# Causal zeros of the first attention: minima on the probabilities (DVE) for mask products (TensorE)

## The reference, cut to what the change touches

Layer 0 is adaptive layer norm, a causal attention with ALiBi bias and 16 heads of 16 dimensions, and a gated feed-forward; layer 1 (window attention, routed experts) is not touched. There are 4 batches of 512 tokens, with 256 features.

## Time and profile before

| quantity | value |
|---|---|
| median of 3 runs | 1125.75 us (1124.83 to 1126.79) |
| the profiled execution: time / span | 1125.26 us / 1123.5 us |
| TensorE busy | 1015.9 us (90%) |
| DVE busy | 571.8 us (51%) |
| ScalarE busy | 369.2 us (33%) |
| GpSimd busy | 157.0 us (14%) |
| exponentials, L565 | 64, mean 1235 ns, 75.2 us busy; 39.5 us idle before them, released by L1360 |
| mask products, L1360 | 256, mean 224 ns, 47.7 us busy |
| from the start of one of L1360 to the next score product's, L1358, in mid-stream | 0.05 to 0.06 us |
| issue of the last `in_const` load on SyncE's queue | 7.77 us, for 0.43 us |
| issue of the load of the rest of `wmod[0]`, 1 MB | 4.34 us, landed 10.5 us later |

### The profile page before, as it was taken

One profiled execution on the slowest core, in us unless ns is written; L12 is line 12 of the kernel. 1 busy time (PEld: TensorE's weight loads), 2 busy tenths in 40 slices (PEclk: granted clock), 3 DMA queues, 4 the chain that ended last, 5 costly groups with the idle time before them and its releaser, 6 DMA issues.

```text
span 1123.5 us, 16047 instructions
## 1 busy us (share of the span) xinstructions
PE 1015.9 (90%) x5671; PEld 716.3 (64%) x5672; DVE 571.8 (51%) x1258; ACT 369.2 (33%) x667; POOL 157.0 (14%) x142
## 2 busy tenths in 40 slices
PE   6869999999999969798999999999988999999990
PEld 4535665566566548577777877787777556566650
DVE  4644773574377235356456646654664452223324
ACT  2235306513530633354335334542542211111110
POOL 2042101200210000130031003102200023000015
PEclk9689999999999989899999999899999999999995
DMA  9731300300030032000000000000120921111105
GB/s 276 223 98 47 85 1 2 88 24 2 10 102 0 3 138 87 9 1 1 1 1 19 0 0 0 19 0 0 35 97 1 379 92 58 42 47 47 40 34 149
DMA packets 44776, 63.48 MB, mean 56 GB/s; under 512 B 6994, under 2 KB 37586, under 8 KB 44222
## 3 DMA queue, kind: packets, MB, share of 16 engines
q1 hardware_dynamic: 42100, 55.78, 15.4%
q0 software_dynamic: 2640, 7.21, 2.0%
HBM read 38.38 MB, written 11.82 MB: 45 GB/s over the span
## 4 chain that ended last, share of the span: by engine, by line
PE 51%; issue 25%; DVE 10%; ACT 7%; POOL 4%; DMA 2%; SPq 1%; POOLq 0%; DVEq 0%; ACTq 0%
PE ps L1531 8%; PE ps L1691 7%; PE ps L1250 7%; PE ps L1604 5%; PE ps L1263 4%; PE ps L1708 4%; PE ps L1596 3%; ACT arena L668 2%; PE ps L1336 2%; PE ps L1358 2%; DVE ssq L983 2%; DVE arena L992 2%; ACT arena L565 2%; PE ps L1544 2%; ACT arena L644 1%
## 5 line engine op out<-in xcount | busy, mean ns | idle before, releaser
L857 DVE TENSOR_REDUCE small<-ps 128x1 f32<-128x512 f32 (+3 forms) x256 | 115.4, 485 | 40.5 <-PE ps L1320 37.5
L1531 PE MATMUL ps<-arena_parts,gates_bc_parts 128*128 128x512 f32 x384 | 109.1, 406 | 4.2 <-DVE arena L992 3.7
L565 ACT ACTIVATE arena<-ps 128x1280 f32<-128x1280 f32 x64 | 75.2, 1235 | 39.6 <-PE ps L1360 39.5
L477 POOL TENSOR_TENSOR rnorm<-ssq,minus_half 128x8 f32<-128x8 f32 x32 | 52.7, 1646 | 242.3 <-DVE ssq L986 242.3
L1531 PEld LDWEIGHTS ps<-arena_parts,gates_bc_parts 128*128 128x128 f32 x384 | 69.0, 188 | 24.0 <-DVE arena L992 9.3
L1691 PE MATMUL ps<-arena,gates_bc 128*128 x184 | 82.9, 593 | 0.5 <-ACT gates_bc L714 0.5
L1318 PE MATMUL ps<-arena 99*128 99x512 bf16 (+3 forms) x256 | 75.0, 328 | 7.0 <-DVE small L857 7.0
L668 ACT ACTIVATE arena<-ps,nmax 128x192 f32<-128x192 f32 (+1 forms) x128 | 50.2, 403 | 93.7 <-DVE nmax L970 93.7
L1250 PE MATMUL ps<-arena_parts,gates_bc_parts 128*128 128x512 f32 x240 | 76.9, 412 | 0.0
L765 DVE SCALAR_TENSOR_TENSOR utmp<-ps,gates_bc 128x256 f32<-128x256 f32 x48 | 20.2, 421 | 105.1 <-PE ps L1604 72.2
L1358 PE MATMUL ps<-arena 102*128 102x512 bf16 (+3 forms) x256 | 57.6, 309 | 12.7 <-DMA arena<-arena 6.6
(11 more groups left out here) (192 smaller groups left out, 1895.8 us busy)
## 6 DMA issues: line engine op xcount, KB each, us to landing
arena<-arena SPq DMA_DIRECT2D x96, 128.0 KB, 2.4
arena<-in_gu SPq DMA_DIRECT2D x8, 1024.0 KB, 14.0
WA<-in_dn SPq DMA_DIRECT2D x8, 512.0 KB, 12.3
routed_rows<-arena SPq DMA_DIRECT2D x23, 128.0 KB, 1.8
gates_bc<-routed_rows SPq DMA_DIRECT2D x23, 128.0 KB, 2.0
routed_out<-gates_bc POOLq DMA_DIRECT2D x23, 128.0 KB, 2.0
x_all<-in_x SPq DMA_DIRECT2D x4, 512.0 KB, 11.6
arena<-in_wkv SPq DMA_DIRECT2D x1, 2048.0 KB
```

What stands on the lines that cost most here:

```text
L565: ac.activation(probs[:, h % 8, :], banks(3 * (h % 2), 3)[:, 0:KM], ACT.Exp, scale=float(D0) ** -0.5).then_inc(s["a_exp"], 1)
L857: v.reduce_max(rowmax[:, NT * h + qt:NT * h + qt + 1], ps[:, banks_of[u % len(banks_of)], 0:(qt + 1) * P], AX_X)\
L1531: last = mm(ps[:, bank + half, :], h[:, c, t * P:(t + 1) * P], w[:, c, col + half * 512:col + half * 512 + 512], start=(i == 0), stop=(i = ...
```

```diff
+        assert o == 15360
         probs = ar(o, 8 * KM).rearrange("p (h n) -> p h n", h=8); o += 8 * KM
...
             v.memset(rowmax, 0.0).then_inc(s["q_ones"], 1)
+
+            dve.wait_ge(s["in_const"], 16 * 6)
+            v.tensor_scalar(maskk[:, :], maskk[:, :], 0.0, 3.0e38, ALU.is_ge, ALU.mult).then_inc(s["q_ones"], 1)
             dve.wait_ge(s["q_ones"], 2)
             dve.wait_ge(s["in_x0"], 16)
             ln_stats(0, 0)
...
             def a_core(b, more):
-                for n in range(4):
-                    if more and n == 2:
-                        ln_apply(2 * b + 1, (b + 1) * NT)
+
+                def causal(*heads):
+                    for h in heads:
+                        dve.wait_ge(s["a_exp"], H0 * b + h + 1)
+                        at = 15360 + KM * (h % 8)
+                        three = ar(at, 3 * S).rearrange("p (k n) -> p k n", k=3)[:, :, 0:P]
+                        v.tensor_tensor(three, three, maskk[:, :].unsqueeze(1).to_broadcast([P, 3, P]), ALU.min)\
+                            .then_inc(s["a_keep"], 1)
+                        one = ar(at + KM_OFF[3], P)
+                        v.tensor_tensor(one, one, maskk[:, :], ALU.min).then_inc(s["a_keep"], 1)
+
+                def values_out(n):
                     dve.wait_ge(s["a_pv"], 4 * b + n + 1)
                     v.tensor_copy(oTs[:, n % 2, :], ps[:, 6, :]).then_inc(s["a_oT"], 1)
-                    if more and n == 0:
-                        ln_stats(2 * b + 1, (b + 1) * NT)
-                    if more and n == 3:
-                        resid_of(b + 1, 0)
+
+                def context(n):
                     dve.wait_ge(s["a_oTT"], 4 * b + n + 1)
...
+                dve.wait_ge(s["q_ones"], 3)
+                causal(0, 1, 2, 3, 4, 5)
+                values_out(0)
+                if more:
+                    ln_stats(2 * b + 1, (b + 1) * NT)
+                causal(6)
+                context(0)
+                causal(7, 8, 9)
+                values_out(1)
+                causal(10)
+                context(1)
+                causal(11)
+                if more:
+                    ln_apply(2 * b + 1, (b + 1) * NT)
+                causal(12, 13)
+                values_out(2)
+                causal(14)
+                context(2)
+                causal(15)
+                values_out(3)
+                if more:
+                    resid_of(b + 1, 0)
+                context(3)
                 if more:
                     resid_of(b + 1, 1)
...
                 def pv(n):
 
-                    pe.wait_ge(s["a_exp"], H0 * b + 4 * n + 4)
+                    pe.wait_ge(s["a_keep"], 2 * (H0 * b + 4 * n + 4))
...
-                        mm(sc[:, at:at + KM_W[kt]], kst[0:STACK, h, kt * P:(kt + 1) * P], qst[0:STACK, h, kt * P:S],
-                           start=True, stop=False)
-                        last = mm(sc[:, at:at + P], identb[:, :], maskk[:, :], start=False, stop=True)
+                        last = mm(sc[:, at:at + KM_W[kt]], kst[0:STACK, h, kt * P:(kt + 1) * P],
+                                  qst[0:STACK, h, kt * P:S], start=True, stop=True)
```

More of the change, by code:

```diff
@@ L280, in program @@
         size_ready gabo_done pre_pool preset ln_stats ln_mv ln_var ln_rstd xhat_ready a_xT a_h a_qk a_p1
-        a_r1 a_p2 a_p3 a_stack0 a_stack1 a_v a_vc a_s1 a_max a_mT a_m1 a_m2 a_m3 a_m4 a_mrow0 a_s2 a_exp
+        a_r1 a_p2 a_p3 a_stack0 a_stack1 a_v a_vc a_s1 a_max a_mT a_m1 a_m2 a_m3 a_m4 a_mrow0 a_s2 a_exp a_keep
         a_pv a_oT a_oTT a_rc a_ctx a_cT a_cTe a_o a_tmp a_x a_xb b_xT b_h b_g b_u b_sg b_gt b_o b_tmp b_x c_xT
```

## The result

| | before | after |
|---|---|---|
| median | 1125.70 us (1124.83 to 1126.79) | 1149.76 us (1148.44 to 1150.20) |
| ratio, 95% interval | | 1.0211 (1.0194 to 1.0229) |
| span of the profiled execution | 1123.5 us | 1148.5 us |
| mean granted clock of TensorE | 0.966 | 0.955 |

The kernel is 2.1% slower. The forecast had the direction but only half of the size: 11.75 us more were forecast, with 1137.5, and 24.06 were measured. TensorE is busy for 1010.7 us where it was for 1015.9, and DVE for 623.3 where it was for 571.8, 51.5 us more.

What follows compares the result with a forecast made beforehand. The prediction took the start and the attention core's loop of TensorE, ScalarE and DVE as the bounds: 1125.75 + 8 (start) + 4.4 (core) = 1138.2, set at 1137.5 us as some of the start may be absorbed; range 1131.0 to 1141.5.

Steps and rivals of the forecast that it cites:

- The start: Before the first layer norm: DVE waits for six small constants, landing near 14 us, and delays the chain through TensorE: +8 us.
- The gain per group: Attention core: removing four mask products saves some 0.22 us per head of TensorE, twice that per group of four heads.
- The cost of a minimum: Attention core, DVE: two minima per head, about 0.56 + 0.29 us, or 0.78 in a stream, fitting under an exponential (1.19).
- The waits by DVE's order: Core: statistics and divisions delay a group's last minima; fourth value product +1.4 us in three batches, 0.2 in the last: +4.4.
- The step that failed: Attention core: durations and waits summed from the rows of the kernel before, with no term for a change of TensorE's clock.

## Why the prediction was wrong

The measured time was 1149.76 us against 1137.5 forecast: slower, as forecast, but by 24 us instead of 12. The main cause is that four losses add up: DVE's early wait for the constants, a collision of the first minimum with GpSimd, the waits that DVE's order makes, and TensorE at half clock in stretches where it had full clock before. Three repairs on top of each other show it: with the wait moved behind the first row maxima the kernel took 1140.83 us (8.9 less), with GpSimd's subtractions moved ahead as well 1134.99 (5.8 less), with each group's last minima taken first as well 1129.53 (5.5 less), and the kernel before took 1125.68 (another 3.8). By the traces each of the last three figures holds some half clock too. The two profiled executions divide the loss by kind, as an estimate from the lengths of the cores: 7.5 us for the start, 3.7 for the collision, 4.5 for the order (three times 1.45 and 0.2) and 10.8 for half clock (1.9, 1.7 and 2.2 in the first three cores, 5.0 behind the last), together 26.5, of which 1.5 come back elsewhere.

- **The start: right.** The step said that DVE's wait for six small constants, queued behind 1 MB of weights, shifts everything by 8 us, as nothing in the chain has slack. With the rewrite and its wait moved behind the first row maxima the kernel took 1140.83 us, 8.9 less; with the wait alone added to the kernel before, 1134.73 against 1126.01, 8.7 more. The landing was put at 14 us and came near 16; the transposes were 9.9 us late, and the first exponential 7.5.
- **The gain per group: right in kind.** 0.44 us per group of four heads was forecast, 7 us in all if nothing else came in; without products and minima a group took 6.11 us instead of 6.60. But the whole kernel then gained only 4.2 us (1121.47), and the first heads of each of the last three cores ran partly at 1.2 GHz, so that these cores became only 0.2 to 0.35 us shorter.
- **The cost of a minimum: right, but not in the first core.** 0.56 + 0.29 us was forecast and is what they took, but for three of 0.9 us beside another GpSimd instruction and the first of all. The first took 5.92 us, because GpSimd was subtracting arrays in SBUF from 79.58 to 88.82 us, four instructions back to back; DVE's instruction began at 83.32 and ended at 89.24. With those subtractions moved ahead it took 0.56 us, at the same place in the program and with the same first use of the mask. The sum had no term for this, though the trace of before had the same subtractions at 71.6 to 80.9 us, over the first exponentials, with DVE idle from 69.1 to 83.1. The Trainium skill, "SBUF — State Buffer", section "Who interferes with whom", says that a DVE instruction with two SBUF inputs contends with a GpSimd instruction that reads SBUF, and that a reduction does not on this chip; the traces agree on both: 5.92 us against 0.56 for the minimum, 6.44 us with and without subtractions beside them for sixteen reductions, whose input is in PSUM here.
- **The waits by DVE's order: right in size at full clock.** 1.4 us per batch was forecast for the fourth value product. In the kernel with the late wait, whose second core kept full clock, it came 1.45 us later, counted from the first exponential. In the changed kernel it came 3.1 us later in that core: 1.66 of them are the second value product's 4.02 us at half clock instead of 2.36, and the rest is the order again. In the last core 0.2 was forecast and measured.
- **The step that failed: every stage was priced at the clock it had before.** The sum took the core as fixed durations and waits, with TensorE at the clock of the rows of before, and put the clock at nothing without a reason; it was worth some 10.8 us of the 25.0 between the two profiled executions, by the estimate above. In the changed kernel the score bursts took 0.72 us with waits of 0.41 us, with waits of 1.1 to 2.4 us for minima besides, and the clock was 1.2 GHz from 75 to 96 us (the kernel before had 67 to 77 us of it there), from 202 to 205, from 294 to 301, and from 420 to 434 us, where it made the work behind the last core 5.0 us longer. In the kernel before, the cores of batches 2 to 4 had none of it, and the work behind them kept 2.4 GHz to 411 us. The removal alone, with no minima, brings stretches of 3.4 us into all three of these cores; the mask products put back beside the minima (1132.22 us) take them out of the first heads again. Both directions tie the early stretches to the lighter TensorE, the one without mask products. For the fall at 202 us, behind a wait of 1.10 us for a minimum, no run separates the two. The fall at the end of the last core stays with the products kept, behind a wait of 2.02 us for the last minimum; it stands in all five profiled kernels with minima and in none of the three without.
- **The range** of 1131.0 to 1141.5 was worked out from these terms alone. Start and order, the two that were seen, make 12.4 us, which the runs bear out (8.7 to 8.9 us for the wait, 1.45 us per batch for the order at full clock); the other half was the collision and the clock, for which it had no term.

What stays open: how the 3.8 us that are left divide between half clock and the wait for the last minimum. In the kernel with all three repairs, executions at a mean granted clock of 0.965 to 0.966 took 1123.9 to 1126.3 us, as fast as the kernel before; those at 0.959 and less took 1129.3 or more. So time and clock go together, but not all of the clock is the change's: the profiled execution of that kernel has four half-clock stretches of 3.4 us between 517 and 829 us, in layer 1, where the kernel before has one of 6.8 us and the changed kernel none, and no run shows why. A part of the wait is a second, smaller collision: the minimum of head 14 took 1.40 us in the second batch, where GpSimd adds the residual bias in SBUF; no run took that one away. Of the 5.8 us that the earlier subtractions gave, the traces place 3.7. And the 5.0 us behind the last core shrank to 1.6 us with the late wait alone, at the same order of DVE, so the size of the clock's part depends on more than the order.

## What to carry to other kernels

Work moved from a busy engine to one with idle time must be followed to three places that a sum of durations leaves out: what the new owner waits for in its own order (a constant that lands late held up everything behind it for 9.9 us), what else runs on GpSimd in the same microseconds (a DVE instruction with two inputs in SBUF waited out the rest of four GpSimd subtractions), and whether TensorE stays busy enough to keep its clock. Removing work from TensorE in a stretch where it already waits for another engine gained little here (4.2 us for 256 products that were busy for 47.7), and where the clock falls just ahead of long products, part of the gain is lost again. When the minima of a group gate the next product, they belong ahead of everything on their engine that nobody waits for yet.

## What the runs showed of the hardware that was not expected

- A DVE instruction that started within a series of GpSimd instructions did not get in between them: it began 3.7 us into a series of 9.24 us and ended 0.42 us after its end. The same instruction takes 0.56 us alone. Beside a single GpSimd addition (197.32 to 200.59 us in the kernel with all three repairs) one began at 199.62 and ended 0.43 us after that addition.
- TensorE's granted clock fell from 2.4 to 1.2 GHz with no long idle time before it. In the second core of the kernel without mask products and without minima the engine was busy in bursts of 0.72 us with waits of 0.41 us (the longest in that core before the fall was 0.79 us), and the clock fell at about 177.5 us and rose again at about 181. With the mask products in the stream, and waits of 0.17 to 0.20 us in the kernel before, it did not. The Trainium skill, "TensorE: Matmul & The Clock Gate", section "What's actually happening", says that the clock is set by how busy the engine has been recently; the rows agree.
- Whether a stretch falls seems to be partly chance: of 15 cores of batches 2 to 4 without mask products in five profiled kernels, 11 had one ahead of the wait for the fourth value product; of nine cores with them in three kernels (the one before, the one with the early wait alone, the one with products kept), none had. Ten executions of one kernel without the products spread over 14.1 us, five with the products kept over 8.9 us.
